# Routed rows added to the output itself, with unused slots adding zeros to rows found on the chip

### What does this kernel compute?

```python
x = x + jnp.tanh(g_xattn[0]) * _L0_xattn_ref(_layernorm(x), ctx_1024, ...)
# second half, on 4 x 1024 tokens of 256 values
shared_out = jnp.sum(jax.vmap(lambda w1, w2, w3: _swiglu(x, w1, w2, w3))(...), axis=0)
scores = jax.nn.sigmoid(x @ router_w)                 # x: the layernormed rows
_, top_idx = jax.lax.top_k(scores + expert_bias, 2)   # 2 of 16 experts
...
def body(acc, ws):
    w1, w2, w3, g = ws
    return (acc + _swiglu(xf, w1, w2, w3) * g[:, None], None)
routed_out, _ = jax.lax.scan(body, jnp.zeros_like(xf), (routed_w1, routed_w2, routed_w3, gf))
x = x + jnp.tanh(g_ffn[0]) * (shared_out + routed_out)
```

### What does the change do?

The base is stored to `out`, and the indirect DMAs add to `out`; `sums`, its copy and the wait before the copy are gone. An unused slot adds zeros (its row of `ys` is zero) to a token's row. That row has to be one that no token of the same tile has: DVE marks places with `left`, TensorE multiplies `row_of` with it 17 times into a list of free rows and spreads the list over the tiles with `span`, and DVE puts together `home_at`. A DMA may now go ahead of the one just before it only where the tile before and the tile after it both have its expert (`inner`). The low parts of the weights are all computed on DVE. POOL makes five more constants, and SyncE loads the tiles that ACT loaded.

```diff
-                const(g.iota(no_home[:, :, 0], pattern=[[1, TILES]], base=T, channel_multiplier=TILES))
+                const(g.iota(no_home[:, :, 0], pattern=[[0, TILES]], base=T, channel_multiplier=0))
...
-        IOTAS = 7
+        IOTAS = 12
...
-                    sp.dma_start(sums_t[:, c], x_chunks[:, c]).then_inc(base_stored, 16)
+                    sp.dma_start(out_t[:, c], x_chunks[:, c]).then_inc(base_stored, 16)
...
                 def load_tile(t, i):
-                    sp.dma_start(xs[i][:], x_rows[bass.ds(t * P, P), :]).then_inc(xs_loaded[i], 16)
-
+                    after(sp, xs_turned, t - 1)
+                    sp.dma_start(xs[i % 2][:], x_rows[bass.ds(t * P, P), :]).then_inc(xs_loaded[i % 2], 16)
+
+                sp.wait_ge(left_marked, 1)
                 load_tile(0, 0)
...
-                for i in range(YS):
-                    sp.wait_ge(ys_stored[i], counts[i])
-                    sp.sem_inc(sp_holds, 1)
-                for c in range(NCH):
-                    rows_ = slice(c * CH, (c + 1) * CH)
-                    sp.dma_start(out_rows[rows_, :].rearrange("(p t) d -> p t d", p=P),
-                                 sums[rows_, :].rearrange("(p t) d -> p t d", p=P)).then_inc(out_stored, 16)
+                run_tiles(sp, 2, TILES, load_tile)
...
-                        out=sums, out_offset=bass.IndirectOffsetOnAxis(ap=tile_home[i][:], axis=0),
+                        out=out_rows, out_offset=bass.IndirectOffsetOnAxis(ap=tile_home[i], axis=0),
                         in_=ys[i][:], in_offset=None, compute_op=ALU.add).then_inc(ys_stored[i], 16)
-                for n in POOL_SPLITS:
-                    e = split_order[n]
-                    pool.wait_ge(w12_hi_ready, n + 1)
-                    g.tensor_tensor(w12_lo[:, e], w12[:, e], w12_hi[:, e].bitcast(F32), ALU.subtract
-                                    ).then_inc(w12_ready_pool, 1)
...
                     then(v.tensor_tensor(same[:, 1:TILES], tile_f[:, 1:TILES], tile_f[:, 0:TILES - 1], ALU.is_equal))
-                    v.scalar_tensor_tensor(tile_wait[:, 1:TILES], same[:, 1:TILES], -16.0, landed[:, YS:YS + TILES - 1],
-                                           ALU.mult, ALU.add).then_inc(tiles_ready, 1)
+                    then(v.memset(inner[:, TILES - 1:TILES], 0.0))
+                    then(v.tensor_tensor(inner[:, 1:TILES - 1], same[:, 1:TILES - 1], same[:, 2:TILES], ALU.mult))
+                    then(v.scalar_tensor_tensor(tile_wait[:, 1:TILES], inner[:, 1:TILES], -16.0, landed[:, YS:YS + TILES - 1],
+                                                ALU.mult, ALU.add))
+                    then(v.tensor_copy(first[:, 0:E], pad_e[:]))
...
+                def count_left():
+                    then(v.tensor_tensor(shift_e[:], end_e[:], pad_e[:], ALU.subtract))
...
+                def mark_left():
                     dve.wait_ge(tiles_ready, 1)
+                    dve.wait_ge(base_stored, 16 * (NCH - 2))
+                    v.tensor_tensor(left[:], place_nr[:].rearrange("p (o n) -> p o n", o=1).to_broadcast([P, E, P]),
+                                    left_at[:].rearrange("p (e o) -> p e o", o=1).to_broadcast([P, E, P]), ALU.is_equal
+                                    ).then_inc(left_marked, 1)
+                def keep_free():
+                    dve.wait_ge(free_turned, 1)
+                    v.tensor_copy(free_all[:], bank[5][0:E + 1, 0:P]).then_inc(free_found, 1)
+                def keep_spare():
+                    dve.wait_ge(spread, 1)
...
+                        if m == 3 and isinstance(c, int) and c == NCH - 1:
+                            mark_left()
...
                                 tiles_experts()
+                                count_left()
...
-                    if n not in POOL_SPLITS:
-                        dve.wait_ge(w12_hi_ready, n + 1)
-                        v.tensor_tensor(w12_lo[:, e], w12[:, e], w12_hi[:, e].bitcast(F32), ALU.subtract
-                                        ).then_inc(w12_ready, 1)
+                    if n == 4:
+                        keep_free()
+                    if n == 6:
+                        keep_spare()
+                    dve.wait_ge(w12_hi_ready, n + 1)
+                    v.tensor_tensor(w12_lo[:, e], w12[:, e], w12_hi[:, e].bitcast(F32), ALU.subtract
+                                    ).then_inc(w12_ready, 1)
...
                 pe.wait_ge(y_added, NCH)
+                pe.wait_ge(left_marked, 1)
+                for e in range(E + 1):
+                    last = mm(bank[5][0:E + 1, 0:P], row_of[:, E - e:2 * E + 1 - e], left[:, e, :] if e < E else ident[:],
+                              start=e == 0, stop=e == E)
+                last.then_inc(free_turned, 1)
                 turn_in(0, 0)
                 turn_in(1, 1)
-                pe.wait_ge(w12_ready, E - len(POOL_SPLITS))
-                pe.wait_ge(w12_ready_pool, len(POOL_SPLITS))
+                pe.wait_ge(free_found, 1)
+                mm(bank[4][:, 0:TILES], free_all[:], span[:], start=True, stop=True).then_inc(spread, 1)
+                pe.wait_ge(w12_ready, E)
                 up(0, 0, expert(0))
```

More of the change, by code:

```diff
@@ L183, in flamingo_block @@
     slot_home = nc.dram_tensor("slot_home", [TILES * P, 2], I32, kind="Internal").ap()
-    sums = nc.dram_tensor("sums", [T + TILES * P, D], F32, kind="Internal").ap()
     def after(eng, semaphore, value):
@@ L1105, in flamingo_block @@
         split_order = up_only + [e for e in range(E) if e not in up_only]
-        POOL_SPLITS = (1, 4, 7, 10, 13)
         LATE = E - 4 * KC * CH // (NR * D)
@@ L1125, in flamingo_block @@
         tile_cmp = scratch[0:1, 0:TILES * E].rearrange("p (t e) -> p t e", e=E)
+        inner = scratch[0:1, 0:TILES]
         at = TILES * E
@@ L1148, in flamingo_block @@
         landed, same = over("hid0", 0, "landed", [1, TILES + YS]), over("hid1", 0, "same", [1, TILES])
-        tile_wait, all_landed = sb("tile_wait", [1, TILES], I32), sb("all_landed", [1, YS], I32)
+        tile_wait = sb("tile_wait", [1, TILES], I32)
+        span, tile_nr = (over("hid0", 96 + i * TILES, n, [(E + 1, P)[i], TILES]) for i, n in enumerate(("span", "tile_nr")))
+        odd = over("hid1", 0, "odd", [P, TILES])
+        free_all = over("hid1", 96, "free_all", [E + 1, P])
+        left_at = over("hid1", 96 + P, "left_at", [P, E])
+        first, last_ = (sb(n, [P, E + 1]) for n in ("first", "last_"))
+        from_, to = (sb(n, [E + 1, 1]) for n in ("from_", "to"))
+        row_of, nr_p = sb("row_of", [P, 2 * E + 1]), sb("nr_p", [P, E])
+        place_nr = over("xs0", 0, "place_nr", [P, P])
+        left = over("x_sb", 2 * CHUNK_TILES * D, "left", [P, E, P])
+        spare = over("slot_f", 0, "spare", [P, TILES])
+        home_f, home_at = over("x_sb", 3 * D, "home_f", [P, TILES]), over("x_sb", 3 * D + TILES, "home_at", [P, TILES], I32)
         idx = [sb(f"idx{i}", [P, CHUNK_TILES, TOPK], I32) for i in range(2)]
@@ L1153, in flamingo_block @@
         homes = over("x_sb", 0, "homes", [P, TILES, 2], I32)
-        tile_home = [sb(f"tile_home{i}", [P, 1], I32) for i in range(YS)]
+        tile_homes = sb("tile_homes", [P, YS], I32)
+        tile_home = [tile_homes[:, i:i + 1] for i in range(YS)]
         EARLY = 2 * CHUNK_TILES * D // (KC * 2 * RH)
@@ L1160, in flamingo_block @@
         gates_in = homes[:].bitcast(F32)
-        sums_t = sums[0:T, :].rearrange("(c p t) d -> p c t d", p=P, t=CHUNK_TILES)
         out_rows = out.rearrange("b q d -> (b q) d")
+        out_t = out_rows.rearrange("(c p t) d -> p c t d", p=P, t=CHUNK_TILES)
         bank = [ps(f"bank{i}") for i in range(8)]
         w12_loaded, w12_hi_ready = sem("w12_loaded"), sem("w12_hi_ready")
-        w12_ready, w12_ready_pool = sem("w12_ready"), sem("w12_ready_pool")
+        w12_ready = sem("w12_ready")
         we_loaded = sem("we_loaded")
@@ L1190, in flamingo_block @@
         base_stored = sem("base_stored")
-        out_stored = sem("out_stored")
-        IOTAS = 7
+        left_marked, free_turned, free_found = sem("left_marked"), sem("free_turned"), sem("free_found")
+        spread, spread_kept = sem("spread"), sem("spread_kept")
+        IOTAS = 12
         N_SCATTER = 2 * 16 * CHUNK_TILES * TOPK
@@ L1237, in _ @@
                 sp.wait_ge(slots_ready, 1)
-                sp.wait_ge(tiles_ready, 2)
+                sp.wait_ge(tiles_ready, 1)
                 load_w3(slice(0, LATE))
@@ L1273, in _ @@
                              ).then_inc(homes_loaded, 16)
-                counts = [sp.value_load(all_landed[0:1, i:i + 1], min_val=16 * (TOPK * T // P // YS),
-                                        max_val=16 * (TILES // YS)) for i in range(YS)]
-                for i in range(YS):
-                    sp.wait_ge(ys_stored[i], counts[i])
-                    sp.sem_inc(sp_holds, 1)
-                for c in range(NCH):
-                    rows_ = slice(c * CH, (c + 1) * CH)
```

(67 more changed lines are left out.)

### What does the profiler show before the change?

How to read it: one execution, slowest core, us unless ns; L and a number is a source line. 1 busy time by engine, 2 the same in 40 slices (tenths; PEclk the granted TensorE clock), 3 DMA queues, 4 the chain that set the end, 5 groups by cost and what they waited for, 6 DMA issues and landing times.

```text
span 934.5 us, 14604 instructions
## 1 busy us (share of the span) xinstructions
PE 808.0 (86%) x4180; PEld 618.7 (66%) x4181; DVE 501.9 (54%) x1286; ACT 351.5 (38%) x676; POOL 332.3 (36%) x344
## 2 busy tenths in 40 slices
PE   4785999999998864899999999999078999999953
PEld 2552665766666443688888888888067888888842
DVE  2573767766866432474434434433855666666632
ACT  2223666666665651333323323322612222222210
POOL 3001012112121200147673471561613655654524
PEclk9786999999999975899999999999579999999977
DMA  8963547647555211953430330311814665665574
GB/s 141 237 187 112 181 123 206 193 137 209 152 170 206 80 46 45 309 178 105 128 94 23 118 96 12 123 67 48 170 37 77 101 101 91 102 102 84 98 219 46
DMA packets 106870, 115.74 MB, mean 124 GB/s; under 512 B 35037, under 2 KB 85581, under 8 KB 106701
## 3 DMA queue, kind: packets, MB, share of 16 engines
q1 hardware_dynamic: 73624, 85.15, 31.5%
q0 software_dynamic: 16640, 18.95, 12.6%
q10 hardware_dynamic: 16565, 11.12, 4.6%
HBM read 61.67 MB, written 57.41 MB: 127 GB/s over the span
## 4 chain that ended last, share of the span: by engine, by line
PE 37%; DMA 10%; DVE 7%; issue 2%; ACT 2%; POOLq 1%; SPq 0%; DVEq 0%; POOL 0%; ACTq 0%
PE bank L1629 10%; PE bank L1630 10%; PE bank L1631 10%; DMA sums<-ys,tile_home 9%; PE bank L1702 4%; DVE w_lo L1558 2%; DVE x_sb L1547 1%; PE bank L1679 1%; PE bank L1695 1%; DVE act_s L1520 1%; ACT act_hi L1396 1%; ACT act_s L1394 1%; DVE act_lo L1523 0%; DMA w<-in_L_ffn_routed_w_dram 0%; POOLq L1344 0%
## 5 line engine op out<-in xcount | busy, mean ns | idle before, releaser
L1354 POOL DMA_INDIRECT sums<-ys,tile_home x80 | 123.8, 1548 | 129.0 <-DVE ys L1586 79.0
L861 DVE TENSOR_REDUCE mx<-S 128x2 f32<-128x308 f32 x256 | 107.5, 471 | 45.6 <-PE S L1036 44.2
L1629 PE MATMUL bank<-xT_hi,s_hi 128*128 128x512 f32 x256 | 100.7, 394 | 1.6 <-DVE act_s L1520 1.2
L1629 PE MATMUL bank<-w_hi,xsT_hi 128*128 x160 | 71.7, 448 | 33.4 <-DVE xsT_lo L1565 33.4
L1630 PE MATMUL bank<-xT_lo,s_hi 128*128 128x512 f32 x256 | 100.3, 392 | 0.0
L1520 DVE TENSOR_TENSOR act_s<-act_s,bank 128x512 f32<-128x512 f32 x64 | 44.0, 687 | 104.5 <-ACT act_s L1394 104.4
L1631 PE MATMUL bank<-xT_hi,s_lo 128*128 128x512 f32 x256 | 99.6, 389 | 0.0
L693 ACT ACTIVATE probs<-S 128x512 f32<-128x512 f32 x160 | 89.8, 601 | 15.3 <-PE S L1048 8.4
L1328 POOL DMA_INDIRECT slots_x<-w,idx x64 | 65.1, 1017 | 74.1 <-DMA w<-xn_rows 52.6
L1394 ACT ACTIVATE act_s<-bank 128x512 f32<-128x512 f32 x64 | 38.2, 597 | 123.4 <-PE bank L1631 123.4
L1702 PE MATMUL bank<-w,hidT 128*128 x320 | 83.3, 383 | 0.4 <-DVE ys L1586 0.4
(11 more groups left out here) (177 smaller groups left out, 1596.2 us busy)
## 6 DMA issues: line engine op xcount, KB each, us to landing
q_st<-query_rows SPq DMA_DIRECT2D x48, 256.0 KB, 4.4
slots_x<-zeros SPq DMA_DIRECT2D x40, 256.0 KB, 4.4
xs<-slots_x ACTq DMA_DIRECT2D x78, 128.0 KB
w<-in_L_ffn_routed_w_dram SPq DMA_DIRECT2D x4, 1792.0 KB, 16.7
x_sb<-in_x_dram SPq DMA_DIRECT2D x8, 512.0 KB, 5.1
query_rows<-qh SPq DMA_DIRECT2D x16, 256.0 KB, 2.0
query_rows<-ql SPq DMA_DIRECT2D x16, 256.0 KB, 2.0
xn_rows<-xn2c SPq DMA_DIRECT2D x8, 512.0 KB, 5.6
```

The lines of the kernel that those rows point to most:

```text
L861: v.reduce_max(mx[:, t, :, p], bank(q, kind, u)[:, 0:2 * SK].rearrange("p (k i) -> p i k", i=2), AX).then_inc(sa_read, 1)
L1354: pool.indirect_dma_start(out=sums, out_offset=bass.IndirectOffsetOnAxis(ap=tile_home[i][:], axis=0), in_=ys[i][:], in_offset=None, comput ...
L1629: mm(out_, lhs_hi, rhs_hi, start=start, stop=False)
```

### How long did it take before?

| what | us or share |
|---|---|
| median of three runs | 931.86 |
| the profiled execution | 936.25, span 934.5 |
| PE busy | 808.0 (86%) |
| DVE busy | 501.9 (54%) |
| POOL busy | 332.3 (36%) |
| 80 indirect DMAs to `sums`, busy on POOL | 123.8, 1.548 each |
| the same, from issue to landing, median (longest) | 3.9 (15.2) |
| 662 to 690 us: granted PE clock, PE busy | 0.52, 7.59 of 28 |
| 722 to 842 us: granted PE clock, PE busy | 1.00, 119.50 of 120 |
| 842 to 891 us: granted PE clock, PE busy | 1.00, 48.89 of 49 |
| 891 to 906 us: granted PE clock, PE busy | 0.83, 5.04 of 15 |

### Faster or slower?

New time over old: 1.0162, so slower.

The changed kernel takes 947.05 us in the median of four runs (946.15 to 948.24), against 932.04 us before (931.71 to 932.22). The ratio is 1.0162, with a 95% interval of 1.0145 to 1.0180: it is slower by 15 us.

A forecast was written before the change was run, and what follows sets the result against it. From 845 us POOL's scatter-adds were taken to bound the kernel, not TensorE. The terms, 932 + 5 (scatters net of copy) + 2.5 (matmuls) + 4 (first chunk, constants), gave about 943, with hiding 941 us; range 930 to 949 us.

The forecast's parts named there:

- The scatters, not TensorE, set the time behind 845 us: Routed stage, 845 us to the end: scatter-adds on POOL set the time; a waiting one starts 4.6 us after the last.
- Six added waits behind 843 us: Late scatters, five at experts' ends and one at the very last tile: 1.8 to 2.9 us more each, about 14 us.
- The copy gives back about 11 us: Scatters after 891.57 us: the copy to the output holds them up, 13.7 us where 4.7 are usual; removal returns about 11.
- All 16 low parts take as long on VectorE as its eleven did beside GpSimd's five: Between the stages: sixteen low parts on DVE alone were to take as long as eleven did while POOL worked beside it.
- the wait for the 17 matmuls costs 2.5 us more: Between the stages: DVE stops for 17 matmuls of 128 columns, about 7 us at half clock, plus 2.5 us after overlap.
- One low part takes 2.06 us beside POOL: Between the stages: DVE ran each low part in 2.06 us while POOL worked beside it, and in 1.23 us alone.
- Some 22 more small operations in the first chunk: First chunk, chain on DVE: some 22 more operations at 0.2 us add 4 us, of which 3 reach TensorE.
- five constants 1 us: POOL makes five more constants, put down as 1 us more.
- Some of the sum of 943 us will hide, so 941: Whole kernel: the terms sum to about 943 us; some of it was expected to hide, leaving 941 us.
- its strongest way to be wrong: Buffers absorb waits around 770 us and first-chunk work, matmuls run at full clock, copy returns 11 against 9: 929 us; faster 0.13.
- the two early waits: Added waits near 768 and 778 us: of their 4.6 us perhaps 3 survive until 843 us.

### Why was the prediction right in its direction and its range, and 6 us too low?

The main cause of the slower kernel is the added wait. An unused slot now adds to a row of a real token. So the scatter of an expert's last tile (the indirect DMA that adds its rows to the output) may no longer overtake that of the tile before it, and in the late part of the routed stage the scatters set the time. With only these waits put into the kernel before, it took 946.5 us against 930.0, 16.5 us more; with the waits of the kernel before (the old waits) and a row for every slot, the changed kernel took 928.6 us, 0.9987 of the kernel before where the whole change stands at 1.0162. What the change gives back is less: without the copy the kernel before took 919.5 us against 930.0, 10.5 us less, and with all low parts on VectorE (DVE) 927.0 us against 931.2, 4 us less. The rest, 13 us, is new work on VectorE, TensorE and GpSimd (POOL); it is worked out, not run alone: the changed kernel with old waits and without a copy is 9.1 us slower than the kernel before without a copy, and 4 of gain are in it.

Point by point:

- *The scatters, not TensorE, set the time behind 845 us.* Right. Without the copy the way from the first scatter to the last was 11.2 us shorter, and the time fell by 10.5 us. With the added waits alone that way was 13.0 us longer in the one traced execution, the shortest of four (944.4 us), and the median rose by 16.5 us.
- *Six added waits behind 843 us cost about 14 us; of two ahead of it, 3 us more are left.* Right in place and size for the changed kernel. In its trace, counted from the first scatter, tile 54 is 3.6 us later than before and tile 69 15.3 us later; the wait of the last tile adds 2.4. But the 3.6 us are not the early waits alone: with only the waits added, tile 54 was 0.8 us later in the traced execution, and with the new work but the old waits 0.2 us. So most of the two early waits can be taken up before tile 54, which the prediction had named as its strongest way to be wrong; why that did not happen in the changed kernel was not tried.
- *The copy gives back about 11 us.* Right for the kernel before: 10.5 us in the run. In the changed kernel's trace tiles 69 to 78 take 22.4 us against 32.1, 9.6 less; in the kernel before without its copy they take 21.0. Of the missing 1.4 us, 1.2 lie ahead of one scatter, that of tile 73, which starts 4.07 us after tile 72, against 2.86 there. With the old waits and a row for every slot the changed kernel has this gap too (4.25 us), so by these traces it comes with the new work and not with the waits or the shared rows. The copy needed no engine of the scatters, but both moved rows of the same buffer by DMA at the same time, and two scatters that take 4.7 us alone took 13.7.
- *All 16 low parts take as long on VectorE as its eleven did beside GpSimd's five, and the wait for the 17 matmuls costs 2.5 us more.* The mechanism was right and the sum 2 us too high. The 16 take 18.3 us where the eleven took 21.8, 3.5 less. The matmuls take 6.26 us, of which DVE waits 4.1, and two small operations add 0.4. Behind the last low part, the way to the first scatter is 1.0 us shorter. These cancel: from the first low part to the first scatter both traces have 34.92 us. The 1.0 us fit TensorE's clock: the tiles' first matmuls ran at 0.43 us, half clock, for 4.2 us in the changed kernel (686.80 to 690.98) and for 6.3 us before (682.95 to 689.29). The 17 matmuls ahead of them are not needed for that: in the kernel before with all low parts on VectorE, which has none of them, that stretch was 3.2 us (676.33 to 679.53). What sets its length stays open.
- *One low part takes 2.06 us beside POOL.* That was an average of two levels: 3.06 us while POOL ran its own, 1.14 us after POOL was done. The sum did not suffer, because it took the eleven together as they were. The Trainium skill, in GPSIMD Engine Reference, section 8 (Key points), says that GpSimd shares its SBUF interfaces with VectorE and contends with VectorE instructions that have two SBUF inputs. The trace agrees: such a subtraction takes 3.06 us beside POOL and 1.14 us without it.
- *Some 22 more small operations in the first chunk add 4 us, 3 of them for TensorE, and five constants 1 us.* Mis-sized: 4 us were put down in all, and 6.2 measured. There are 17 more (22 where five were), and they take 3.7 us more. From the operation that opens the shared expert to its last low part the trace has 6.2 us more: 1.0 until the first product, and 5.2 in the chunks. TensorE waited 4.9 us in one piece where it had waited 1.2 us, and then worked at about half clock (granted 0.57) until 418 us, a cost that the prediction did not have. With the operations dealt out over three column blocks the kernel took 940.6 us; the stop and the low clock were gone, and the chunks took 4.3 us less in the trace.
- *Some of the sum of 943 us will hide, so 941.* This step failed. No more hid than the terms had taken off already, because the three places (first chunk, low parts, scatters) come one after another on the same chain. Up to the first scatter the terms gave 6.5 us and the traces have 6.7, which is luck: the first chunk was 2.2 us too low, and the low parts with the matmuls 2.0 too high. From the first scatter to the last the terms gave 6 us, of which the sum took 5, and the traces have 8.1: the two early waits came 0.6 us higher, the other six 0.2, and the return of the copy was 1.4 short. So of the 6 us, 2.5 had been taken off for hiding, 1 went with the lower end of 5 to 6 us, and 2.1 with these sizes.

### What carries over to other kernels?

A buffer with spare rows buys the right to run writes out of order. When it is given up, count the waits that come back, one by one, from the starts in the trace, and set them against the traffic saved; here 4 MB of copy were worth 10.5 us and eight waits 16.5. Small serial operations belong where the engine has idle time in each round: 22 of them in one block stopped TensorE for 4.9 us, and dealt out over three blocks for no more than 1.4 us at a time. And when terms lie one behind the other on one chain, add them and take nothing off.

### What did the runs show of the hardware that was not expected?

A subtraction of 128x1024 values on VectorE, with both inputs in SBUF, took 3.06 us while GpSimd did the same on other data, and 1.14 us once GpSimd had stopped. Moving GpSimd's five of 16 to VectorE made the kernel 4 us faster, not slower: beside GpSimd five of VectorE's own took 1.92 us longer each, 9.6 us in all, and the five that it was spared would have taken it 5.7 us.

A stop of TensorE of 4.9 us was followed by matmuls at half clock (0.43 us in place of 0.23) for about 3 us, in the middle of a stage that otherwise has the full clock.
